# Two units share one block of weighed values, and the diagonal masks become strips, in the loop of the second attention

**Trace summary.** One profiled execution on the slowest core, in us unless ns is written; L12 is line 12 of the kernel. 1 busy time (PEld: TensorE's weight loads), 2 busy tenths in 40 slices (PEclk: granted clock), 3 DMA queues, 4 the chain that ended last, 5 costly groups with the idle time before them and its releaser, 6 DMA issues.

```text
span 585.9 us, 14110 instructions
## 1 busy us (share of the span) xinstructions
PE 512.5 (87%) x4378; PEld 387.8 (66%) x4379; DVE 389.1 (66%) x1017; ACT 347.9 (59%) x721; POOL 170.3 (29%) x231
## 2 busy tenths in 40 slices
PE   2998746996999997577999999999996799799996
PEld 1422125464999974266888878778875455799994
DVE  4599966463444437994999999999995482244434
ACT  6311038422555527885999999999995723355531
POOL 0277730055233330463021221111211027033330
PEclk9999977899999998995999999999999799799999
DMA  8990000002211118475744224224000001311105
GB/s 293 358 163 0 1 1 1 1 32 58 41 43 40 33 40 144 153 242 174 270 128 133 64 76 134 75 59 134 1 3 1 0 19 51 48 44 39 43 10 144
DMA packets 79501, 48.26 MB, mean 82 GB/s; under 512 B 11284, under 2 KB 75722, under 8 KB 79460
## 3 DMA queue, kind: packets, MB, share of 16 engines
q1 hardware_dynamic: 76968, 43.58, 27.2%
q0 software_dynamic: 2496, 4.22, 2.3%
HBM read 32.11 MB, written 16.58 MB: 83 GB/s over the span
## 4 chain that ended last, share of the span: by engine, by line
PE 63%; DVE 17%; issue 9%; ACT 8%; DMA 2%; POOL 1%; DVEq 0%; SPq 0%; ACTq 0%; POOLq 0%
PE PS L789 9%; PE PS L620 7%; PE PS L627 7%; PE PS L636 7%; PE PS L806 5%; PE PS L546 4%; PE PS L553 3%; DVE PS L935 3%; ACT xn L1321 3%; PE PS L746 3%; DVE arena L944 3%; PE PS L558 2%; PE PS L765 2%; PE PS L751 2%; PE PS L821 2%
## 5 line engine op out<-in xcount | busy, mean ns | idle before, releaser
L1450 ACT ACTIVATE xT<-PS,nmax 128x256 f32<-128x256 f32 x256 | 101.2, 486 | 12.1 <-DVE nmax L1225 10.9
L1221 DVE TENSOR_REDUCE mxs<-PS 128x4 f32<-128x1024 f32 x64 | 78.4, 1224 | 2.2
L1525 POOL DMA_INDIRECT token_out<-arena,slot_ids x46 | 45.2, 983 | 103.3 <-DVE arena L1100 103.3
L1384 ACT ACTIVATE arena<-PS 128x512 f32<-128x512 f32 x46 | 27.5, 597 | 75.7 <-PE PS L620 75.7
L1107 DVE TENSOR_TENSOR arena<-arena,PS 128x512 f32<-128x512 f32 x46 | 31.7, 688 | 59.3 <-PE PS L627 53.2
L1457 ACT COPY arena<-PS 128x512 f32<-128x512 f32 x128 | 70.6, 624 | 0.4 <-PE PS L789 0.4
L789 PE MATMUL PS<-C,xT 128*128 128x128 f32 x512 | 69.5, 279 | 1.1 <-ACT arena L1457 0.9
L789 PEld LDWEIGHTS PS<-C,xT 128*128 128x128 f32 x512 | 55.6, 142 | 5.9 <-ACT xT L1450 1.0
L1519 POOL DMA_INDIRECT slot_rows<-xn,slotu x32 | 31.1, 973 | 82.6 <-DVE slotu L1055 73.5
L1218 DVE COPY_PREDICATED PS<-msk,PS 128x512 f32<-128x512 uint8 x64 | 44.2, 690 | 12.7 <-POOL nsd_now L1562 6.8
L1510 POOL TENSOR_TENSOR arena<-arena 128x512 f32<-128x512 f32 x32 | 40.4, 1267 | 38.1 <-DVE arena L944 34.4
(11 more groups left out here) (152 smaller groups left out, 970.4 us busy)
## 6 DMA issues: line engine op xcount, KB each, us to landing
arena<-query_parts SPq DMA_DIRECT2D x96, 128.0 KB
query_parts<-arena SPq DMA_DIRECT2D x12, 384.0 KB, 3.2
w<-w_dram SPq DMA_DIRECT2D x2, 2048.0 KB, 14.0
arena<-key_parts SPq DMA_DIRECT2D x24, 128.0 KB
slot_rows<-crow SPq DMA_DIRECT2D x2, 1483.5 KB, 12.9
arena<-slot_rows SPq DMA_DIRECT2D x46, 64.5 KB, 1.9
w3t<-w_dram SPq DMA_DIRECT2D x8, 256.0 KB, 6.0
arena<-token_out SPq DMA_DIRECT2D x8, 256.0 KB, 4.1
```

The source lines that it names most:

```text
L1221: nc.vector.tensor_reduce(mxs[:, k % 2], main, AX_X, ALU.max).then_inc(s_max.sem, 1)
L1450: nc.scalar.activation(pr[:, k % 2, a], main[:, a], ACT.Exp, scale=SCALE, bias=nmax[:, (k // HG) % 2, h:h + 1]).then_inc(s_exp.sem, 1)
L1525: pool.indirect_dma_start(token_out[:, :], bass.IndirectOffsetOnAxis(ap=slot_ids[:, s:s + 1], axis=0), er[:, s], None, bounds_check=TOK - ...
```

**Starting point.**

| what | value |
|---|---|
| median of 3 runs | 590.0 us (588.5 to 590.16) |
| profiled execution, its own time | 588.02 us |
| span of that execution | 585.9 us |
| PE matmul busy | 512.5 us (87%) |
| DVE busy | 389.1 us (66%) |
| ACT busy | 347.9 us (59%) |
| granted TensorE clock, 320 to 440 us | 1.00 |

**Task.**

```python
term1 = jnp.einsum('bhqd,bhkd->bhqk', Q, K)
term2 = jnp.einsum('bhqd,kd->bhqk', Q, r)
term3 = jnp.einsum('hd,bhkd->bhk', u, K)[:, :, None, :]
term4 = jnp.einsum('hd,kd->hk', v, r)[None, :, None, :]
scores = (term1 + term3 + _rel_shift(term2 + term4)) / jnp.sqrt(jnp.asarray(dk, dtype=x.dtype))
attn = jax.nn.softmax(scores, axis=-1)
out = jnp.einsum('bhqk,bhkd->bqhd', attn, V).reshape(B, S, H * dv)
return out @ Wo + bo
```

**Modification.** Heads are dealt anew to the units: a pair of units holds the even and the odd heads of eight. The values of a head sit in the first or second half of its 32 columns (`OW` is 16), zeros in the other half, so that two units add up into one 128x128 block in bank 7, which DVE copies once per pair; two transposes per tile turn it, into the rest of bank 7, behind the turning of the weights. The mask is written first, as four narrow matmuls (32 rows, 33 columns for each head, all heads of a bank at once), and the scores accumulate on it. In the tile `qt == 0` the scores of the other side come first, then the wait for all four exponentials, then the masks of both main banks. DVE copies the output rows after the maximum's following work instead of before it. GpSimd lays the values out with two copies in place of one.

```diff
@@ -48,6 +48,15 @@
 UNITS = BATCH * UPB
 BODY = 2 * UPB
 VW = 32
+HALVES = 2
+OW = VW // HALVES
+
+
+def head_of(hg, a):
+
+    return 2 * HG * (hg // 2) + 2 * a + hg % 2
+
+
 
 C_ID, C_EPS = 0, 128
@@ -188,7 +197,7 @@
         used[0] = before_rests
         prT = cut(2, HG, QT * P)
         vring = cut(2, QT, H * VW)
-        osb = cut(2 * HG, P)
+        osb = cut(4, P)
         assert used[0] <= after_rests
         pr = xT[:, 0:TOK].rearrange("p (a b t) -> p a b t", a=2, b=HG)
         used[0] = before_parts
@@ -725,7 +734,18 @@
                 pe.wait_ge(b_tokv.sem, b_tokv.item(2 * NC - 1))
                 pe.wait_ge(b_nsd.sem, b_nsd.item(0))
 
-                def scores(i, k, tile_out):
+                def hide_next(place):
+
+                    heads = place.shape[1]
+                    for g in range(P // VW):
+                        rows = slice(VW * g, VW * (g + 1))
+                        cols = slice(VW * g, min(VW * (g + 1) + 1, P))
+                        wide = cols.stop - cols.start
+                        nc.tensor.matmul(place[rows, :, cols], cb[:, 0, rows],
+                                         cb[:, 1, cols].rearrange("p (a j) -> p a j", a=1).to_broadcast([P, heads, wide]),
+                                         start=True, stop=False, tile_position=(0, VW * g), skip_group_check=True)
+
+                def scores(i, k):
                     u = i * BODY + k
                     k = k % BODY
                     par, qt, hg = k // UPB, (k // HG) % QT, k % HG
@@ -738,14 +758,12 @@
                     def all_keys():
 
                         for a in range(HG):
-                            h = HG * hg + a
+                            h = head_of(hg, a)
                             if a % 2 == 0:
 
                                 pe.wait_ge(s_exp.sem, s_exp.spare(u * HG + (a + 1), 2 * HG))
                             if qt == 0:
-                                nc.tensor.matmul(main[:, a], qup[par][0:STK + 1, h, q], kst[par][0:STK + 1, h],
-                                                 start=(a % 2 == 0), stop=False, skip_group_check=True)
-                                ins = nc.tensor.matmul(main[:, a, 0:P], cb[:, 0], cb[:, 1],
+                                ins = nc.tensor.matmul(main[:, a], qup[par][0:STK + 1, h, q], kst[par][0:STK + 1, h],
                                                        start=False, stop=True, skip_group_check=True)
                             else:
                                 ins = nc.tensor.matmul(main[:, a], qlo[par][0:STK, h, q], kst[par][0:STK, h],
@@ -755,28 +773,27 @@
                     def other_side():
 
                         pe.wait_ge(s_pick.sem, s_pick.spare(u, 1))
-                        if tile_out is not None:
-
-                            pe.wait_ge(s_otc.sem, s_otc.item(tile_out))
                         for a in range(HG):
-                            h = HG * hg + a
+                            h = head_of(hg, a)
                             other = PS[:, 4, a * P:(a + 1) * P]
                             if qt == 0:
                                 ins = nc.tensor.matmul(other, qlo[par][0:STK, h, q], kst[par][0:STK, h, q],
                                                        start=(a == 0), stop=True, skip_group_check=True)
                             else:
-                                nc.tensor.matmul(other, qup[par][0:STK + 1, h, q], kst[par][0:STK + 1, h, q],
-                                                 start=(a == 0), stop=False, skip_group_check=True)
-                                ins = nc.tensor.matmul(other, cb[:, 0], cb[:, 1], start=False, stop=True,
-                                                       skip_group_check=True)
+                                ins = nc.tensor.matmul(other, qup[par][0:STK + 1, h, q], kst[par][0:STK + 1, h, q],
+                                                       start=False, stop=True, skip_group_check=True)
                         return ins
 
-                    if tile_out is None:
+                    if qt == 0:
                         other_side()
-                        ins = all_keys()
+                        pe.wait_ge(s_exp.sem, s_exp.spare(u * HG + HG - 1, 2 * HG))
+                        for b in range(2):
+                            hide_next(PS[:, 2 * (k % 2) + b].rearrange("p (a j) -> p a j", a=2))
                     else:
-                        all_keys()
-                        ins = other_side()
+                        pe.wait_ge(s_pick.sem, s_pick.spare(u, 1))
+                        hide_next(PS[:, 4].rearrange("p (a j) -> p a j", a=HG))
+                        other_side()
+                    ins = all_keys()
                     ins.then_inc(s_scores.sem, 1)
 
                 def turn(u, k):
@@ -791,6 +808,12 @@
                         if a % 2 == 1:
                             ins.then_inc(s_turn.sem, 1)
 
+                def turn_out(k):
+
+                    for g in range(2):
+                        ins = nc.tensor.transpose(PS[:, 7, (g + 1) * P:(g + 2) * P], osb[:, ((k - 7) // 2 + g) % 4], ident)
+                    ins.then_inc(s_ot.sem, 1)
+
                 def weigh(i, k):
                     u = i * BODY + k
                     k = k % BODY
@@ -799,45 +822,32 @@
                     if k % UPB == 0:
 
                         pe.wait_ge(b_vring.sem, b_vring.item(i * 2 + par))
-                    pe.wait_ge(s_avc.sem, s_avc.spare(u, 1))
                     for j in range(QT):
                         for a in range(HG):
-                            h = HG * hg + a
+                            h = head_of(hg, a)
                             ins = nc.tensor.matmul(PS[VW * a:VW * (a + 1), 7, 0:P],
                                                    vring[:, par, j, h * VW:(h + 1) * VW],
                                                    prT[:, k % 2, a, j * P:(j + 1) * P],
-                                                   start=(j == 0), stop=(j == QT - 1), tile_position=(0, VW * a),
-                                                   skip_group_check=True)
+                                                   start=(hg % 2 == 0 and j == 0), stop=(hg % 2 == 1 and j == QT - 1),
+                                                   tile_position=(0, VW * a), skip_group_check=True)
                     ins.then_inc(s_av.sem, 1)
-
-                def turn_out(i, k, u_min):
-
-
-                    pe.wait_ge(s_avc.sem, s_avc.item(i * BODY + (k - 5)))
-
-                    pe.wait_ge(s_otc.sem, s_otc.spare(i * (BODY // HG) + (k - 8) // HG, 1))
-                    pe.wait_ge(s_pick.sem, s_pick.item(i * BODY + (k - 1) if u_min is None else min(u_min, UNITS) - 1))
-                    for a in range(HG):
-                        ins = nc.tensor.transpose(PS[:, 4, a * P:(a + 1) * P], osb[:, (k - 8 + a) % (2 * HG)], ident)
-                    ins.then_inc(s_ot.sem, 1)
 
                 def step(i, k, u_min=None):
 
                     u = i * BODY + k
                     free_run = u_min is None
-                    turns = k % HG == 0 and (free_run or u_min >= 8)
-                    if turns:
-                        turn_out(i, k, u_min)
                     if free_run or u_min < UNITS:
-                        tile_out = i * (BODY // HG) + (k - 8) // HG if turns else None
-                        if k >= BODY:
-                            scores(i + 1, k - BODY, tile_out)
-                        else:
-                            scores(i, k, tile_out)
+                        scores(*((i + 1, k - BODY) if k >= BODY else (i, k)))
                     if free_run or 2 <= u_min < UNITS + 2:
                         turn(u - 2, k - 2)
+                    if k % 2 == 1 and (free_run or u_min >= 5):
+                        pe.wait_ge(s_avc.sem, s_avc.item(i * (BODY // 2) + (k - 5) // 2))
+                    if k % HG == 0 and (free_run or 8 <= u_min < UNITS + 3):
+                        pe.wait_ge(s_otc.sem, s_otc.item(i * (BODY // HG) + (k - 8) // HG))
+                    if k % HG == 3 and (free_run or u_min >= 7):
+                        turn_out(k)
                     if free_run or 3 <= u_min < UNITS + 3:
-                        weigh(i, k - 3) if k - 3 < BODY else weigh(i + 1, k - 3 - BODY)
+                        weigh(*((i, k - 3) if k - 3 < BODY else (i + 1, k - 3 - BODY)))
 
                 for k in range(5):
                     step(0, k, k)
@@ -845,7 +855,7 @@
                     for k in range(5, BODY + 5):
                         step(i, k)
                 last = UNITS // BODY - 1
-                for k in range(5, BODY + 5):
+                for k in range(5, BODY + 4):
                     step(last, k, last * BODY + k)
 
@@ -1201,12 +1211,13 @@
                 nc.vector.scalar_tensor_tensor(out=nsd[:], in0=PS[:, 6, 0:NT * H].rearrange("p (n h) -> p n h", h=H),
```

(42 more changed lines are left out.)

**After the run.** The kernel now needs 1.2% less time.

The changed kernel takes 582.5 us (median of 4 runs, 581.07 to 585.79), the kernel before 589.34 us (median of 4). The ratio is 0.9881, with a 95% interval of 0.9848 to 0.9914: about 1.2% faster. The profiled executions took 581.07 and 588.02 us, with spans of 579.3 and 585.9 us.

The account below looks back on a forecast made before the run. The second attention's loop bounds the kernel, its waits mostly on PE; removed PE work and waits give 0.4 to 0.6 us per tile, cut for ACT to 0.3 to 0.4 over 16 tiles, 5 to 6 us: 584.8 us, range 579.5 to 591.

Parts of the forecast that it names:

- PE's halved turning: Turning of the output on PE, once per tile: transposes halved, 0.59 to about 0.3 us per tile, on the path.
- The waits around bank 4: Waits around the output's transposes, such as L1218 behind L770, go: 0.8 us in 80, or 0.1 per tile.
- DVE's halved copy: DVE's copy of the weighed block is halved: 0.288 us less per pair, 0.58 per tile, on the path.
- ACT as the cap on the gain: ACT loses no work and needs 10.0 us per tile of 10.6, so 0.3 to 0.4 per tile is expected.
- The masks as neutral: Masks in the scores nearly neutral: second query tile about 0.1 us less per unit, first tile about 0.15 more.
- The way to the slower side: Full 0.17 us switches plus eight slow narrow matmuls: 32 units lose 0.4 us, 13 against 8 gained; slower 0.14.

**Why the prediction was right on the time and wrong on two of its reasons.**

The main cause of the gain is the turning of the output. It left bank 4 and it takes two transposes instead of four. The loop's pace tells it best, the time per tile of four units, read from the starts of DVE's maximum: 10.62 us before, 10.28 changed. Before, the bank-4 scores of the first unit of each second query tile could be written only after DVE had copied the output rows out of that bank, and DVE's pick then waited for those scores. With the two transposes put back in bank 4, ahead of the scores on PE, and the rest of the change kept, a tile took 10.50 us: the bank carries 0.21 of the 0.34 us. In that kernel PE waited 0.41 us for the row copy once in two tiles, which is nearly the whole 0.21 per tile; in the kernel before the same wait was 0.24 us. With the transposes in the new bank but done twice, a tile took 10.46 us: the shorter turning on PE is worth 0.18. Both were measured in the changed kernel, and they overlap a little, as their sum of 0.39 shows: counted from the kernel before, all that is left of the change without the new bank is worth 0.13, and without the shorter turning 0.16.

- **The total was right.** 584.8 us was forecast, with 0.3 to 0.4 us per tile; it is 582.5 us and 0.34 per tile. About 1.1 us more came behind the last unit, which the forecast did not count.
- **PE's halved turning, forecast at 0.3 us per tile on the path: right in kind, too large.** Putting two transposes back cost 0.18. The forecast halved a chain row of 0.60 us that reaches to the end of the last transpose, because the chain leaves PE there. The loads of the four transposes take 0.42 us and those of two 0.25, and two more transposes delay what follows on PE by 0.22.
- **The waits around bank 4, forecast at 0.1 us per tile: under-sized by half.** They were read from one row of waits, the 0.8 us in 80 that DVE's pick waited. Putting the bank back cost 0.21. The wait begins on PE, 0.24 us behind the row copy in the kernel before, and the 0.20 us on DVE are its echo; the forecast counted only the echo.
- **DVE's halved copy, forecast as 0.58 us per tile less on the path: wrong.** With the copy put back in every unit, and PE waiting for it, a tile took 10.30 us, 0.02 more than changed. The copies take about 0.4 us per tile of DVE, since the next instruction begins 0.21 us behind the start of each. DVE was 94% busy before and 92% after, and pieces of it stood in the chain at the end of tiles, but it had waits to fill: its time waiting for the scores fell from 2.2 to 1.2 us in 80 when the copies came back, and the third unit of a sequence's second tile grew by 0.2 us, of which the next sequence's first unit gave 0.16 back.
- **ACT as the cap on the gain, forecast from 10.0 us of work per tile: wrong as far as the runs show.** After the change ACT is busy 38.83 of 40 us, yet a small exponential more per tile, which takes 0.10 us of ACT, cost 0.02. That the gain ended at 0.34 because little more had been taken from PE's path fits this, but no run shows it.
- **How the sum was made: luck.** The forecast called 0.58 us of DVE, 0.3 of turning and 0.1 of waits all part of the path, then summed only PE's work and waits, to 0.4 to 0.6, and cut that to 0.3 to 0.4 for ACT, though ACT's 10.0 us of 10.62 would have left room for 0.6. The turning taken too large, the bank taken too small and a cap that was none met in a figure that fits.
- **The masks as neutral: right, and shown from both sides.** Full masks put back in the changed kernel: 10.31 us per tile; narrow masks alone in the kernel before: 10.62, no change. As forecast, the second query tile gains by the narrow masks and the first loses: 0.30 and 0.24 us in four units, where 0.4 and 0.6 were forecast. A unit of the first tile costs PE about 2.5 us in both kernels. Before, each of its four full masks took 0.06 us in the chain, 0.24 together, and each head's scores 0.11; now the eight narrow masks take 0.17, and the four heads' scores behind them 0.55 instead of 0.44. PE's weight loads pause where full and strip work meet, 0.17 us ahead of the strips of the weighing and 0.16 to 0.20 behind strips, but only 0.10 and 0.06 around the eight narrow masks. The Trainium skill's page "TensorEngine Tiling (Array Packing)", section "Key Properties", says that a change of the tiling mode drains TensorE; this trace agrees, with pauses of 0.16 and 0.17 us at such places.
- **The way to the slower side, 594 us through eight slow narrow matmuls and full switches in each unit, did not come.** The eight masks take 0.17 us from their start to that of the scores behind them.

What stays open: 0.6 us of the gain lies in later layers whose code is the same, and no run was made for it; among the runs that keep the shared block this stretch scatters by 0.5 us. GpSimd's second copy of the values was not tried by itself either.

**What to carry to other kernels.**

A PSUM bank that serves two purposes ties its readers and writers together: look for a transfer that must be read out before the next scores may be written, and read the wait where it begins, since the row of the engine that waits last may show only its echo. When three engines are all over 90% busy, neither the shares nor the chain say which one sets the pace: put a known bit of work on each in turn, take its size from start to start and not from its duration, and see where the time goes up. And when two units can add up in one accumulator, the gain may lie less in the copy that is saved than in the room that becomes free beside it.

**What the runs showed of the hardware.**

- Additional work on a nearly full engine may cost almost nothing: two copies per tile on DVE (92% busy), about 0.4 us from start to start, and a small exponential on ACT (97% busy), 0.10 us, each cost 0.02 us in 10.28, while two transposes on PE, 0.22 us, cost 0.18.
- An instruction's duration is not what it takes of its engine. ACT's small exponential lasts 0.23 us and the next instruction begins 0.10 us after its start; DVE's copy of a 128x128 block lasts 0.28 us and the next begins after 0.21. Nor is the duration fixed: the mean of ACT's block copy rose from 624 ns before to 644 ns after, and that of the exponential from 486 to 507 ns, with the same shapes. Eight added instructions of 0.23 us raised ACT's busy time by 0.3 us in 80.
- Narrow matmuls run next to each other: eight masks of 128x66 in strips of 32 columns were loaded in 0.12 us and began and ended within 0.24 us, where one full mask of the kernel before lasts 0.22 us.

```profile
356.39 0.12 PEld L744 LDWEIGHTS PS<-cb 128*32 128x32 bf16 x8
356.40 0.24 PE L744 MATMUL PS<-cb 128*32 128x66 bf16 x8
```
